# Dense one-hot groups issued in pairs, earlier dense statistics, a bias moved into a matmul, and a reordered last tile

### What is the reference?

```python
# layer 0: three GCN convolutions over (edge_index, self loops), then a linear map of all four states
for l in range(3):
    hw = h_list[l] @ conv_w[l].T
    agg = segment_sum(hw[src] * dinv[src] * dinv[dst], dst)
    h_list.append(elu(agg + conv_b[l]) + h_list[l])
x = layernorm(x + concat(h_list, axis=1) @ lin_w.T + lin_b)
# layer 1: relational convolution with 8 relations made of 4 bases
W = einsum('rb,bio->rio', w_comp, bases)
agg[r, dst] += x[src] * edge_weight          # sorted by dst, 103125 edges, 3125 nodes
x = layernorm(x + einsum('rni,rio->no', agg, W))
```

### Which lines change?

Octets are issued in pairs k, k+1 behind the tile where the even one stood, in four banks (2, 3 and 6, 7) instead of three; the wait on ScalarE is for the octet two before. `finish` writes into unused columns of bank 0, `finish_dense` into bank 5. `finish_dense` goes from tile 18 to tile 10, `finish` from tile 24 to tile 15, the dense statistics from batch 8 to batch 6, and `ahead_of`, for which `finish` waits, from the end of batch 8 to batch 7. The bias is added by 25 one-row matmuls in the first term, in place of one VectorE addition (L1248) after the third convolution. In the last tiles the dense products go two to a tile, and the last five nodes are folded before the last statistics.

```diff
-        OCTET_BANKS = ((6, 7), (2, 6), (7, 2))
+        OCTET_BANKS = ((2, 3), (6, 7))
 def octet_bank(k, w):
-            return (6, 2)[w] if k % QD == QD - 1 else OCTET_BANKS[k % QD % 3][w]
+            return OCTET_BANKS[k % 2][w]
...
-    HB = 7
+    HB = 4
...
                 if c == RELS // 2 + 1:
-                    dve.wait_ge(s_back[4], 16)
-                    link(V.tensor_tensor(yt[0:BLK], yt[0:BLK], linbB[0:BLK, None, :].broadcast_to([BLK, NBLK, D]), ALU.add))
...
 # VectorE, chunk
                         if q == 0:
                             octet(c, QA)
+                            octet(c, QA + 1)
+                        if q == 6 and rank >= 1:
+                            if rank == 1:
+                                dve.wait_ge(s_x1r, 48)
+                            stats_dense(c - 1)
                         moving(c, q, rank == 0)
...
-                        for k in range(QA + 1, end):
+                        if q == 7 and rank >= 1:
+                            ahead_of(c, HB)
+                        for k in range(QA + 2, end, 2):
                             if STEP.index(k - QA) - 1 in range(BT * q, BT * q + BT):
-                                prepare(c, k)
-                                octet(c, k)
-                        if q == 8 and rank >= 1:
-                            ahead_of(c, HB)
-                            if rank == 1:
-                                dve.wait_ge(s_x1r, 48)
-                            stats_dense(c - 1)
+                                for m in (k, k + 1):
+                                    prepare(c, m)
+                                    octet(c, m)
...
-                        if q == 9:
+                        if q == 8:
                             if rank >= 1:
                                 stats(c - 1)
...
 # VectorE, the end
                 ahead_of(C, 2)
+                link(V.tensor_tensor(few, accN[0][:, :, AT:AT + LNODES], carry[:, :, 0:LNODES], ALU.add))
                 stats_dense(DH - 1, 6)
-                stats(C - 1)
-                norm_dense(DH - 1, False)
-                few = aggf[:, :, 0:LNODES]
-                link(V.tensor_tensor(few, accN[0][:, :, AT:AT + LNODES], carry[:, :, 0:LNODES], ALU.add))
                 dve.wait_ge(s_mu, C * TB + -(-LTILES // BT))
                 V.tensor_tensor(few, accN[2][:, :, 0:LNODES], few, ALU.add).then_inc(s_af, 1)
+                norm_dense(DH - 1, False)
+                stats(C - 1, 3)
+                stats_last()
                 norm(C - 1, False)
-                stats_last()
                 norm_last()
...
 # TensorE
                     for q, s in enumerate(blocks_of(j)):
-                        last = T.matmul(ps[0:BLK, 7, D * q:D * (q + 1)], hT[:, BLK * s:BLK * (s + 1)], linI[:, :], start=True, stop=True)
+                        last = T.matmul(ps[0:BLK, 7, D * q:D * (q + 1)], hT[:, BLK * s:BLK * (s + 1)], linI[:, :], start=True, stop=False)
+                        last = T.matmul(ps[0:BLK, 7, D * q:D * (q + 1)], onesrow[0:1, :], linrow[0:1, :], start=False, stop=True)
...
                     pe.wait_ge(s_md, 2 * (c * QD + (k + 1)))
-                    if k >= 1:
-                        pe.wait_ge(s_se, c * (2 * QD) + 2 * k - 1)
+                    if k >= 2:
+                        pe.wait_ge(s_se, c * (2 * QD) + 2 * (k - 1))
...
                         if j == DJ:
                             pe.wait_ge(s_se, c * (2 * QD) + 2 * QD)
+                            if rank >= 1:
+                                pe.wait_ge(s_dv, c)
                         if j >= DJ:
                             dense(j - DJ, half)
                         if rank >= 1:
-                            if j == 18:
-                                if rank >= 2:
-                                    pe.wait_ge(s_fv, c - 1)
+                            if j == 10:
                                 finish_dense(c - 1)
-                            if j == 24:
+                            if j == 15:
                                 pe.wait_ge(s_af, c)
-                                pe.wait_ge(s_dv, c)
                                 finish(c - 1)
                         k = QA + STEP[j + 1]
-                        if STEP[j] < STEP[j + 1] < QD and k < end:
+                        if STEP[j] < STEP[j + 1] < QD and STEP[j + 1] % 2 == 0 and k < end:
                             octet(c, k)
+                            octet(c, k + 1)
...
 # TensorE, the last tiles
-                    if j < DLEFT:
-                        dense(TPB - DJ + j, 0)
-                    if j == LTILES - 1:
+                    for k in range(2 * j, min(2 * j + 2, DLEFT)):
+                        dense(TPB - DJ + k, 0)
+                    if j == LTILES - 2:
+                        pe.wait_ge(s_dv, DH - 1)
                         finish_dense(DH - 1, 6)
-                        pe.wait_ge(s_af, C)
-                        pe.wait_ge(s_dv, DH - 1)
-                        finish(C - 1)
+                pe.wait_ge(s_af, C)
+                finish(C - 1, 3)
```

More of the change, by code:

```diff
@@ L57, in build_program @@
     KC = QA - (-DLEFT * QD // TPB)
-    KR = QA - (-23 * QD // TPB)
+    KR = QA - (-16 * QD // TPB)
     NP3 = 3 * NB
     ND = NB * NBLK
-    assert NCHK == DH + 1 and DN == 8 * QD and KC < QD <= KR < QA + QD - 1 and PG <= 6
+    assert NCHK == DH + 1 and DN == 8 * QD and KC < QD <= KR < QA + QD - 1 and PG <= 6 and QA % 2 == 0 and QD % 2 == 0
     PADN = 4095
@@ L92, in build_program @@
     ABOVE = P - WBACK
-    SPLIT = (P * BT) * 7 // TPB - WBACK
-    HB = 7
+    SPLIT = (P * BT) * 4 // TPB - WBACK
+    LW = P * (4 * BT - 1) // TPB + WN
+    HB = 4
     SPILL = LO[TPB - 1] + WN - P
@@ L214, in build_program @@
         h_old = [carve(at, N, fp32, 4) for at in (0, A_H1, A_H2)]
+        linrow = carve(0, D, fp32, 4)
+        onesrow = carve(512, BLK, fp32, 4)
         srcI = carve(12544, TS, u32, 4)
@@ L220, in build_program @@
         wE = carve(A_W, EC, fp32, 4)
-        linbB = carve(A_LB, D, fp32, 4)
         nodeD = carve(A_NODE, PAIRS, fp32, 4)
@@ L242, in build_program, with turned @@
         aggD = work[:, 2, 0:NB * DN].rearrange("p (b n) -> p b n", b=NB)
-        accN = [ps[:, k, 0:NB * P].rearrange("p (b n) -> p b n", b=NB) for k in range(3)]
+        accN = [ps[:, k, 0:NB * w].rearrange("p (b n) -> p b n", b=NB) for k, w in enumerate((LW, P, P))]
+        assert LO[HB * BT] >= SPLIT and P - SPLIT + SPILL <= P and NB * LW + D <= 512
+        def turned(bank):
+            return ps[:, bank, 512 - D:512] if bank == 0 else ps[:, bank, 0:D]
         bnst = carve(A_BN, UBT * 8, fp32, 4).rearrange("p (t s) -> p t s", t=UBT)
@@ L250, in build_program @@
         idxg = carve(A_BN + 736, TPB, u32, 4)
+        few = carve(12000, NB * LNODES, fp32, 4).rearrange("p (b n) -> p b n", b=NB)
+        assert 12000 >= 11488 + 4 * P and 12000 + 4 * NB * LNODES <= 12544
+        fstL = carve(A_BN, 16, fp32, 4)
         iota_w = carve(11264, WN, fp32, 4)
@@ L351, in build_program @@
         s_hs = sem("h_stored")
-        s_back = [sem(f"reloaded{r}") for r in range(6)]
-        s_xb = sem("x_plus_bias")
+        s_back = [sem(f"reloaded{r}") for r in range(5)]
         s_lin = sem("lin_ready")
         s_linI = sem("first_term_weights_ready")
+        s_row = sem("bias_row_loaded")
+        s_one = sem("row_of_ones_made")
         s_y0 = sem("first_term_ready")
@@ L685, in _ @@
                 sp.dma_start(raws[a][TAILR - 1:TAILR, 6, 0:LEFT], arr[E - LEFT:E].rearrange("(p e) -> p e", e=LEFT)).then_inc(s_raw[a], 16)
+            sp.wait_ge(s_idxs, 1)
+            sp.dma_start(linrow[0:1, :], lin_b.rearrange("(o d) -> o d", o=1)).then_inc(s_row, 16)
             sp.wait_ge(s_dinv, 1)
@@ L722, in _ @@
             sp.dma_start(tyE[:, 0:DC], edge_d[2][:, 0:DC]).then_inc(s_back[1], 16)
-            sp.dma_start(linbB[:, :], lin_b.rearrange("(o d) -> o d", o=1).broadcast_to([P, D])).then_inc(s_back[1], 16)
             for l in range(1, LAYERS):
@@ L782, in _ @@
             pool.wait_ge(s_idxs, 1)
+            nc.gpsimd.memset(onesrow[0:1, :], 1.0).then_inc(s_one, 1)
             for b in range(UB):
@@ L1010, in _ @@
                 act.wait_ge(s_fv, NCHK)
-                nc.scalar.activation(fst[0:LNODES, 8:9], fst[0:LNODES, 7:8], ACT.Sqrt, bias=epst[0:LNODES, 0:1]).then_inc(s_fs, 1)
+                nc.scalar.activation(fstL[0:LNODES, 8:9], fstL[0:LNODES, 7:8], ACT.Sqrt, bias=epst[0:LNODES, 0:1]).then_inc(s_fs, 1)
             with act.Else():
@@ L1221, in _ @@
             dve.wait_ge(s_hs, 32)
-            dve.wait_ge(s_back[1], 48)
+            dve.wait_ge(s_back[1], 32)
             for c in range(NCH):
@@ L1246, in _ @@
                 if c == RELS // 2 + 1:
-                    dve.wait_ge(s_back[4], 16)
-                    link(V.tensor_tensor(yt[0:BLK], yt[0:BLK], linbB[0:BLK, None, :].broadcast_to([BLK, NBLK, D]), ALU.add))
                     dve.wait_ge(s_cq, 3)
```

(47 more changed lines are left out.)

### What did one profiled run look like?

The page is one execution under the profiler, slowest core; times in us unless marked ns, Lnnn a source line. Parts: engine busy times, 40 slices in busy tenths (PEclk is TensorE's granted clock), DMA queues, the critical chain, the costliest instruction groups (busy, mean ns, idle before and its releaser), DMA issues.

```text
span 1109.4 us, 23479 instructions
## 1 busy us (share of the span) xinstructions
PE 1010.8 (91%) x9505; PEld 663.9 (60%) x9508; DVE 802.5 (72%) x1702; ACT 445.5 (40%) x1027; POOL 509.2 (46%) x542
## 2 busy tenths in 40 slices
PE   1766899889999999999399999999999999999997
PEld 1664565556644475448276666666666666666664
DVE  4699999888526764898776777777677777767753
ACT  1588898888400030004433233233233333333320
POOL 5044000000047700000377777777777777777773
PEclk9788999889999999999589999999999999999999
DMA  5163000000101010010522222222222222222221
GB/s 159 53 193 90 4 1 2 1 1 1 59 14 27 18 59 1 1 58 13 135 54 54 60 55 58 58 54 59 60 52 57 58 54 56 61 51 58 58 52 36
DMA packets 48801, 55.34 MB, mean 50 GB/s; under 512 B 15543, under 2 KB 39129, under 8 KB 48182
## 3 DMA queue, kind: packets, MB, share of 16 engines
q0 software_dynamic: 16240, 31.95, 11.5%
q1 hardware_dynamic: 32454, 21.87, 6.9%
HBM read 42.10 MB, written 8.49 MB: 46 GB/s over the span
## 4 chain that ended last, share of the span: by engine, by line
PE 68%; DVE 19%; issue 6%; SPq 2%; ACT 2%; DMA 2%; DVEq 1%
PE ps L1684 21%; PE ps L1537 21%; PE ps L1663 11%; PE ps L1678 9%; DVE arena L1107 9%; SPq L681 2%; PE ps L1526 2%; DVE dinv_all L1336 2%; DVE hT L1296 2%; PE ps L1691 1%; PE ps L1697 1%; DVE u L1330 1%; PE ps L1484 1%; DMA dinv_col<-dinv_scratch 1%; DVE arena L1259 1%
## 5 line engine op out<-in xcount | busy, mean ns | idle before, releaser
L837 POOL DMA_INDIRECT arena<-x_scratch,arena x437 | 412.5, 944 | 166.3 <-issue 127.4
L1537 PE MATMUL ps<-arena,u 125*128 125x480 fp8e5 (+1 forms) x1575 | 361.8, 356 | 1.2 <-ACT arena L891 1.2
L972 ACT COPY arena<-ps 125x400 f32<-125x400 f32 x364 | 170.3, 525 | 355.2 <-PE ps L1678 317.8
L1684 PE MATMUL ps<-arena,u 125*128 125x448 f32 x650 | 297.8, 539 | 0.0
L1537 PEld LDWEIGHTS ps<-arena,u 125*128 125x128 bf16 x1575 | 153.3, 98 | 108.1 <-ACT arena L891 1.7
L1663 PE MATMUL ps<-hT,arena 128*128 128x160 f32 x874 | 200.5, 322 | 2.8 <-DVE hT L1296 2.5
L1107 DVE TENSOR_TENSOR arena<-arena 128x2048 bf16<-128x2048 bf16 (+2 forms) x158 | 189.9, 1259 | 17.1 <-PE ps L1526 14.0
L1663 PEld LDWEIGHTS ps<-hT,arena 128*128 128x128 f32 x874 | 144.7, 191 | 87.1 <-issue 74.5
L1526 PE MATMUL ps<-arena 128*128 128x125 bf16 x1256 | 148.5, 231 | 35.8 <-DVE arena L1107 34.2
L1678 PEld LDWEIGHTS ps<-dinv_all,u 64*128 64x128 bf16 x4368 | 109.5, 96 | 103.6 <-issue 83.0
L1526 PEld LDWEIGHTS ps<-arena 128*128 128x128 bf16 x1256 | 106.4, 103 | 89.3 <-DVE arena L1107 50.9
(11 more groups left out here) (187 smaller groups left out, 707.4 us busy)
## 6 DMA issues: line engine op xcount, KB each, us to landing
arena<-x_scratch,arena POOLq DMA_INDIRECT x437
arena<-hT SPq DMA_DIRECT2D x2, 1562.5 KB, 7.1
edge_scratch<-arena SPq DMA_DIRECT2D x5, 403.0 KB, 5.8
arena<-in_x_dram SPq DMA_DIRECT2D x1, 1562.5 KB
dinv_all<-dinv_scratch SPq DMA_DIRECT2D x1, 1562.5 KB, 8.7
h_scratch<-hT SPq DMA_DIRECT2D x1, 1562.5 KB, 6.8
first_term_scratch<-arena SPq DMA_DIRECT2D x1, 1562.5 KB
arena<-first_term_scratch SPq DMA_DIRECT2D x1, 1562.5 KB
```

The lines of the kernel that those rows point to most:

```text
L837: nc.gpsimd.indirect_dma_start(out=gat[:, j, :], out_offset=None, in_=x1_d, in_offset=bass.IndirectOffsetOnAxis(ap=idxg[:, j:j + 1], axis= ...
L972: nc.scalar.copy(o, ps[0:BLK, octet_bank(k, w), 0:4 * ND].rearrange("p (i m) -> p m i", i=4)).then_inc(s_se, 1)
L1537: return T.matmul(ps[:, agg_bank(l, c), 0:CW[c]], u[0:BLK, s, k, :], region[:, s, 0:CW[c]], start=(first and s == 0 and k == 0), stop=(end ...
L1684: last = T.matmul(ps[:, 5, 0:NB * DN].rearrange("p (b n) -> p b n", b=NB), xb[0:BLK, s, :], sD[half][0:BLK].rearrange("p (b v) n -> p b v ...
```

### How fast was the old version?

| what | value |
| --- | --- |
| median of the runs | 1112.25 us |
| profiled execution, its span | 1111.17 us, 1109.4 us |
| TensorE matmul, VectorE, ScalarE, GpSimd busy | 91%, 72%, 40%, 46% |
| TensorE busy in 720 to 1040 us | 318.39 of 320 us |
| the same stretch: VectorE, ScalarE, GpSimd | 229.76, 106.05, 238.54 us |
| TensorE's granted clock, 530 to 560 us and 720 to 1040 us | 0.52 and 1.00 |
| last weighted tile starts, last VectorE instruction starts | 1099.05 us, 1106.13 us |
| last product of the third convolution (L1537) ends | about 509.6 us |

### What happened to the run time?

Slower: a run takes 1.4% more time than it did.

The changed kernel takes 1126.18 us (median of ten runs, 1119.37 to 1132.09) against 1111.8 us (ten runs, 1105.36 to 1113.79): ratio 1.0141, 95% interval 1.0107 to 1.0176. It is slower by 1.4%, where 1105 us was forecast. The profiled execution takes 1125.75 us, its span is 1123.9 us; that of before was 1109.4 us.

A forecast was written before the change was run, and what follows sets the result against it. TensorE was taken to bound the chunks, busy 318.39 of 320 us. From 1112: pairs -23, wait for the fold +22, head -3, bias addition -2, end -2, small matmuls +1, about 1105 us, range 1090 to 1121.

The forecast's parts named there:

- The gain from pairs: In the chunks, a pair of octets pays one changeover: 0.2 to 0.35 us for each of 87 pairs, 23 us likeliest.
- The wait for the fold: At tile 15, TensorE's transform of the sums waits for VectorE's fold: 1.5 to 2.4 us in 12 chunks, 22 us likeliest.
- The bias in a matmul: In the early stage, the 25 small bias matmuls cost up to 1 us.
- The small gains: Head without wait for a first eviction, about 3 us; bias addition off the chain, about 2; reordered end, about 2.
- The way it named to about 1131 us: In the chunks, a stall of 3.5 us each, 42 in all, with pairs gaining only 17; slower by over 1%: chance 0.19.

### Why was the prediction wrong?

**The main cause, outright.** The change lost 14.5 us of span in two places. TensorE's new wait for VectorE's fold lowers TensorE's own clock: in seven of twelve chunks the granted clock fell towards its lower level behind the wait (0.59 in the 4 us behind one of them), and each of these took 1.67 us more, 11.7 us in all; the waits themselves, 21.8 us, took back about what the pairs saved. And 25 one-row bias matmuls made the early stage 9.1 us longer. The head and the end gave 6.3 us back. With the transform of the sums five tiles later and the bias back on VectorE, all else as changed, the kernel took 1102.28 us, 0.6% faster than before; the later transform alone gave 1110.27 us, the bias on VectorE alone 1115.22 us.

**The gain from pairs: right.** Forecast: issuing octets two at a time saves 0.2 to 0.35 us a pair, 23 us in all. A pair measures 1.41 us with its changeover against 1.72 for two octets, 0.31 saved, or 27 us for 87 pairs.

**The wait for the fold: right as a mechanism, and in its own size.** Forecast: TensorE stands before its transform of the sums until VectorE has written two octets and folded, 1.5 to 2.4 us in each of 12 chunks, 22 in all. TensorE waited 21.8 us in 12 waits, nine of them 2.05 to 2.22 us and three shorter, 0.27 to 1.16 us. Where the clock stayed up, a chunk took 42.1 us against 42.04: the two cancel, as forecast.

**What the wait does to the work behind it: missed.** The prediction counted the wait as its own length and the work behind it at full clock. But a dense product behind it took 1.49 us instead of 0.75. Moving the transform behind tile 20, with the pairs kept, left the clock at 1.00 in ten of eleven stretches of 42 us and shortened the chunks from 508.4 to 492.6 us. The two falls left in that run stood behind waits of 2.26 and 2.16 us for a gather. Not every such wait lowers the clock: of the nine waits of 2.05 to 2.22 us after the change, two did not, and what decides it stays open.

**The bias in a matmul: the term that failed by most.** Forecast: up to 1 us early, a term without a working. Measured: 9.1 us at the last aggregation. A one-row matmul between 128-row ones takes 0.41 us at the higher clock, and so does its neighbour, which takes 0.23 among its own kind. For 25 blocks of the two that is 14.8 us more work at the higher clock (an estimate, 25 x (0.82 - 0.23)), and TensorE had been idle for 15.3 of the 50 us from 60 to 110 us. It went from 66 and 73% busy in the two halves of that stretch to 98 and 94% and became the bound of a stage that VectorE had set, and its granted clock in the second half was 0.59 instead of 0.80. With 128 rows in the bias matmul (1/128 times the bias in all rows) a block took 0.44 us instead of 0.82, and the first aggregation started at 98.2 us instead of 108.8. So each matmul costs 0.19 us less at the higher clock when the number of rows stays the same. The Trainium skill ("TensorEngine Tiling (Array Packing)", Key Properties) states that changing the tiling mode drains TensorE; the 0.19 us would fit that, but no run here shows that a one-row matmul is such a change of mode. How much of the 9.1 us is the changes themselves and how much the lower clock was not tried apart.

**The small gains: near.** Forecast: 3 us for the head of the second half, where octets no longer wait for an eviction, 2 for the VectorE addition that went, 2 for the reordered end. Measured 5.3 for the first two together (the addition is 1.5 of it, by the run that put it back) and 1.0 for the end.

**The range.** Its top, 1121 us, left room for a longer wait but not for two losses at once. The way it named to about 1131 us, a wait of 3.5 us in every chunk, is near in time but did not happen: no wait for the fold was longer than 2.22 us.

### What carries over to other kernels?

A short wait of TensorE can cost nearly its length again: here 2.05 to 2.22 us of waiting were followed by 1.67 us of slower work in seven of nine cases. Put a dependent step so late that its producer is surely done, and look at the granted clock behind each new wait. Count a small matmul in another shape by what it does to its neighbours too (here 2 x 0.19 us) and not by its columns alone, and give it their shape when it stands between them. Before shortening the fullest engine, add up the next one per iteration: here GpSimd's 33 gathers of 1.25 us stood 0.8 us below the chunk.

### What did the runs show that was not expected?

- One-row matmuls slow down their 128-row neighbours as well: 0.41 us from start to start for either, against 0.22 for both when each has 128 rows.
- The granted clock was 0.50 from 90 to 105 us after the change, where TensorE's records are full (15 us busy of 15), so a full busy row is no promise of the higher clock. The reason stays open.
- The same wait of 2.2 us lowered the clock in some chunks and not in others of one execution. The runs of the changed kernel spread over 12.7 us; such falls may be a part of that, but this was not followed run by run, and the kernel before, without such a fall in its chunks, spreads over 8.4 us.
